# New places in a partition for the operands of TensorE in a two-layer cross-attention

## What was changed

Gaps (`step_over`) are laid between the buffers, and the two halves of the transposed context get rows of 128 instead of 120 elements, of which 120 are used. No instruction is added, removed or given another shape.

```diff
+        def step_over(name, size):
+
+            st.enter_context(nc.sbuf_tensor(name, [P, size // 4], F32))
+
...
         w0o_hi, w0o_lo = sb("w0o_hi", [P, DC, D], F32R), sb("w0o_lo", [P, DC, D], F32R)
+        step_over("gap_w1q", 320)
         w1q_hi, w1q_lo = sb("w1q_hi", [P, DC, E1], F32R), sb("w1q_lo", [P, DC, E1], F32R)
+        step_over("gap_w1v", 192)
         w1v_hi, w1v_lo = sb("w1v_hi", [P, DC, E1], F32R), sb("w1v_lo", [P, DC, E1], F32R)
         w1o_hi, w1o_lo = sb("w1o_hi", [P, EC, D], F32R), sb("w1o_lo", [P, EC, D], F32R)
+        step_over("gap_w1k", 320)
         w1k_sb = sb("w1k_sb", [P, DC, E1])
...
+        step_over("gap_xT", 352)
         xT_hi, xT_lo = sb("xT_hi", [P, DC, T], F32R), sb("xT_lo", [P, DC, T], F32R)
-        cT_hi, cT_lo = sb("cT_hi", [P, DC, CTX], F32R), sb("cT_lo", [P, DC, CTX], F32R)
+        cT_rows = [sb("cT_hi", [P, DC, P], F32R), sb("cT_lo", [P, DC, P], F32R)]
+        cT_hi, cT_lo = cT_rows[0][:, :, 0:CTX], cT_rows[1][:, :, 0:CTX]
         onehot = sb("onehot", [CTX, NEIGH, T], F32R)
         q0 = sb("q0", [P, TT, D])
+        step_over("gap_kv", 192)
         kv_hi, kv_lo = sb("kv_hi", [CTX, 2, D], F32R), sb("kv_lo", [CTX, 2, D], F32R)
...
         x1n = o0
+        step_over("gap_x1T", 416)
         x1T_hi, x1T_lo = sb("x1T_hi", [P, DC, T], F32R), sb("x1T_lo", [P, DC, T], F32R)
         oT_hi, oT_lo = x1T_hi, x1T_lo
+        step_over("gap_q", 320)
         q_hi = [sb(f"q_hi{n}", [P, 2, T], F32R) for n in range(2)]
         q_lo = [sb(f"q_lo{n}", [P, 2, T], F32R) for n in range(2)]
 
 
+        step_over("gap_k", 192)
         k_hi, k_lo = sb("k_hi", [P, EC, 2 * CTX], F32R), sb("k_lo", [P, EC, 2 * CTX], F32R)
         v_sb = sb("v_sb", [P, 2, E1])
...
+        step_over("gap_probs", 128)
         probs = [sb(f"probs{n}", [P, HG, CTX]) for n in range(4)]
         pT_sb = sb("pT_sb", [P, 2, HG, T])
         c_hi, c_lo = sb("c_hi", [P, EC, T], F32R), sb("c_lo", [P, EC, T], F32R)
```

## The computation

```python
# layer 0: 16 heads of 16, three neighbouring context rows for each token
q = split(rmsnorm(x, gamma_q) @ Wq.T)
kn = rmsnorm(ctx, gamma_kv); k = split(kn @ Wk.T); v = split(kn @ Wv.T)
mask = abs(ctx_pos - idx[:, :, None]) <= 1
w = where(mask, square(relu(q @ k.T / sqrt(hd))), 0)
x = x + ((w / max(w.sum(-1), 1e-6)) @ v) @ Wo.T
# layer 1: 16 heads of 64, softmax over all 120 context rows
normed = x * rsqrt(mean(x * x) + eps) * norm_w
q, k, v = split_heads(normed @ wq), split_heads(ctx @ wk), split_heads(ctx @ wv)
out = x + (softmax(q @ k.T) @ v) @ wo
```

## Baseline

| | |
|---|---|
| time, median of 3 runs | 1336.39 us (1336.13 to 1337.07) |
| profiled execution: its span (the trace gives no other time of it) | 1335.6 us |
| TensorE matmul busy | 1275.5 us (96%), 10,048 matmuls |
| TensorE weight load busy | 1148.3 us (86%), 10,048 loads |
| VectorE busy | 864.5 us (65%) |
| ScalarE busy | 931.2 us (70%) |
| GpSimd busy | 472.4 us (35%) |
| TensorE clock granted, tenths of full speed in 40 slices | 8 and 7 in the first two, 9 in all others |

### One profiled run, no edit

One profiled execution on the slowest core, in us unless ns is written; L12 is line 12 of the kernel. 1 busy time (PEld: TensorE's weight loads), 2 busy tenths in 40 slices (PEclk: granted clock), 3 DMA queues, 4 the chain that ended last, 5 costly groups with the idle time before them and its releaser, 6 DMA issues.

```text
span 1335.6 us, 30764 instructions
## 1 busy us (share of the span) xinstructions
PE 1275.5 (96%) x10048; PEld 1148.3 (86%) x10048; DVE 864.5 (65%) x1649; ACT 931.2 (70%) x3309; POOL 472.4 (35%) x555
## 2 busy tenths in 40 slices
PE   4899999999999999999999999999999999999997
PEld 3788889888889988889888889888889888889886
DVE  7567676667676666676666765676765676765663
ACT  4566866767766777766777766767766767767665
POOL 5243423343423334423344323334323434323422
PEclk8799999999999999999999999999999999999999
DMA  6011011110011100011100111100111100111000
GB/s 211 28 36 28 9 36 35 36 32 26 13 35 35 35 28 22 21 35 35 36 27 13 31 35 36 35 27 8 35 35 35 36 27 8 35 35 36 9 1 16
DMA packets 46636, 43.10 MB, mean 32 GB/s; under 512 B 11472, under 2 KB 45776, under 8 KB 46544
## 3 DMA queue, kind: packets, MB, share of 16 engines
q1 hardware_dynamic: 46544, 42.22, 10.4%
HBM read 33.82 MB, written 8.39 MB: 32 GB/s over the span
## 4 chain that ended last, share of the span: by engine, by line
PE 93%; ACT 2%; DVE 2%; issue 2%; DMA 0%; POOL 0%; SPq 0%; POOLq 0%; ACTq 0%; DVEq 0%
PE turn_ps L831 28%; PE turn_ps L991 13%; PE score_ps L831 13%; PE c_ps L975 10%; PE g_ps L917 9%; PE pT_ps L962 8%; PE g_ps L858 7%; PE g_ps L831 3%; PE turn_ps L882 2%; ACT pT_sb L459 1%; DMA idx_in<-in_idx 0%; DVE prod L630 0%; ACT probs L451 0%; ACT q_hi L443 0%; DVE w1v_lo L715 0%
## 5 line engine op out<-in xcount | busy, mean ns | idle before, releaser
L324 POOL TENSOR_TENSOR probs<-probs,rsum 128x480 f32<-128x480 f32 x256 | 253.1, 989 | 808.3 <-DVE rsum L679 808.3
L451 ACT ACTIVATE probs<-score_ps,neg_max 128x120 f32<-128x120 f32 x1024 | 356.2, 369 | 51.9 <-DVE neg_max L675 51.8
L443 ACT ACTIVATE q_hi<-turn_ps 128x512 fp32r<-128x512 f32 x128 | 76.6, 598 | 224.0 <-PE turn_ps L831 224.0
L451 ACT ACTIVATION_READ_ACCUMULATOR probs<-score_ps,neg_max 128x1 f32 x1024 | 220.5, 215 | 0.0
L962 PE MATMUL pT_ps<-ident,probs 128*120 128x128 f32 x1024 | 157.7, 276 | 28.7 <-ACT pT_sb L459 25.7
L675 DVE TENSOR_REDUCE neg_max<-score_ps 128x4 f32<-128x480 f32 x256 | 166.4, 650 | 17.6 <-PE score_ps L831 13.3
L459 ACT ACTIVATE pT_sb<-pT_ps 120x512 f32<-120x512 f32 x256 | 153.2, 599 | 30.7 <-PE pT_ps L962 29.0
L962 PEld LDWEIGHTS pT_ps<-ident,probs 128*120 128x120 f32 x1024 | 112.8, 137 | 65.2 <-POOL probs L324 48.1
L991 PE MATMUL turn_ps<-w1o_hi,c_hi 128*128 128x256 f32 x512 | 148.0, 289 | 1.9 <-DVE c_lo L576 1.4
L831 PE MATMUL turn_ps<-x1T_hi,w1q_hi 128*128 128x256 f32 x512 | 148.4, 290 | 0.0
L831 PE MATMUL score_ps<-k_hi,q_hi 128*128 128x240 f32 x512 | 145.1, 283 | 0.7 <-DVE q_lo L576 0.7
(11 more groups left out here) (107 smaller groups left out, 3329.6 us busy)
## 6 DMA issues: line engine op xcount, KB each, us to landing
xT_in<-in_xT SPq DMA_DIRECT2D x32, 256.0 KB, 2.7
x_in<-in_x SPq DMA_DIRECT2D x32, 256.0 KB, 3.3
out<-y SPq DMA_DIRECT2D x32, 256.0 KB, 2.2
ctxT_in<-in_ctxT SPq DMA_DIRECT2D x32, 120.0 KB, 2.4
ctx_in<-in_ctx SPq DMA_DIRECT2D x32, 120.0 KB, 3.4
idx_in<-in_idx SPq DMA_DIRECT2D x32, 120.0 KB, 3.5
v_sb<-in_w1v SPq DMA_DIRECT2D x1, 1024.0 KB, 7.8
w1q_raw<-in_w1q SPq DMA_DIRECT2D x1, 1024.0 KB, 10.0
```

The source lines that it names most:

```text
L324: pool.tensor_tensor(p, p, rsum[:, g % 4, :].unsqueeze(2).broadcast_to([P, HG, CTX]), ALU.mult).then_inc(norm_done, 1)
L443: act.activation(q_hi[k % 2][:, :, :].rearrange("p a n -> p (a n)"), turn_ps[BANK[f"q_{k}"]][:, :], ACT.Copy).then_inc(q_hi_done, 1)
L451: last = act.activation(probs[g % 4][:, h, :], score_ps[g % 2][:, h * CTX:(h + 1) * CTX], ACT.Exp, bias=neg_max[:, g % 4, h:h + 1], accum_ ...
```

## Expected

TensorE was taken to bound the kernel, with 93% of the chain that ended last. Terms of 9, 8, 3, 2 and 4 us made 26 us, of which 21 remained after waits: 1315 us, range 1288 to 1337.

## Measured

New time over old: 0.997, so close to no change.

The changed kernel takes 1331.93 us (median of 5 runs, 1331.38 to 1334.07), the kernel before in the same comparison 1337.07 us (1336.13 to 1338.05). The ratio is 0.997 with a 95% interval of 0.9957 to 0.9982: faster by 5 us, 0.2 to 0.4%. The profiled execution has a span of 1331.7 us where before had 1335.6.

What follows compares the result with a forecast made beforehand.

Steps and rivals of the forecast that it cites:

- the gathers: Term of the sum: 768 gather matmuls, 4 ns less each, 3 us on TensorE.
- the scores: Term of the sum: 1,536 score matmuls of 240 columns, brought from 112 to 107 ns, 8 us.
- the layer 1 queries: Term of the sum: 1,536 query matmuls, 6 ns less each, 9 us.
- the layer 0 queries: Term of the sum: 384 first-layer query matmuls, 6 ns less each, 2 us.
- a clash between weight load and moving stream: Reading of unequal TensorE holds: the clash depends on the distance between stationary and moving operands.
- The step that read the places: Operand distances mod 512: last product 192; queries, gathers and scores 0; first-layer query 160.
- 192 the other way: Nearly all operand pairs afterwards lie 320 apart, taken as mod 512 equivalent to the last product's 192, reversed.
- I expect the pace of the last product everywhere: Matmuls of 256 columns should reach the last product's 114 ns; queries had 120, gathers 118.
- The layer 1 values and the layer 0 keys and values: Term of the sum: value and kv products, by the same pace, an estimated 4 us.
- Its own stays: The last product (L991) should keep its own pace, 114 ns each, after the change.
- The fifth of the gain that waits for other engines were to take back: Waits for ScalarE and GpSimd, which keep their pace, take back about a fifth of 26 us, leaving 21.

## Looking back

### Why the prediction was right in its direction and four times too large

The main cause, outright: the pace of a matmul of 256 columns, each behind its own weight load, depends on the distance between its two operands mod 256, and the change brought three products to a distance of 64: the queries of layer 1 from 128, the gathers from 0 and the queries of layer 0 from 160. With TensorE alone, each stretch measured in one execution, distances 0, 128 and 160 take 119 to 120 ns for each matmul, and 64 takes 113 or 118. Counted from start to start in the kernel, the three products lost 5.0, 1.6 and 1.4 us; the last product took 2.6 us more and the scores 0.6, and TensorE lost 4.5 us in all.

Two real kernels bound what the largest term, the layer 1 queries, is worth. With their weight alone moved in the kernel before, to distance 64 at other places, the queries lost 5.1 us and the time went from 1336.9 us to 1334.4, about half of the change's gain. With their weight alone put back to its old distance in the changed kernel, the queries gave back 3.2 us, yet the time was 1333.55 us, so most of the gain stayed with the other moves together. No run moved the gathers' or the layer 0 queries' operands alone, so the shares of these two rest on the sums of starts, one execution of each kernel.

What was right. The prediction said that TensorE's hold on each matmul was the only thing the change could act on, that the unequal holds in the trace came from a clash between weight load and moving stream, and that it goes by the distance of the two. TensorE alone, with every other engine at rest, shows the same spread, and two places of the moving operand give the same paces at every distance but 64. How load and stream get in each other's way is not shown. That the direction came out right was in part luck, for the distances that the prediction reasoned from were wrong.

What failed, term by term, for 21 us were forecast and 5 came:

- The step that read the places. They were added up, and the sum went wrong at the small buffers of layer 0. The stationary operand of the last product, the model of the fast pace, was believed to lie 192 above its moving one, and the change to bring the others to 320, "192 the other way", where they would be as fast. In truth the last product lay at 320 already. The two are not alike: alone, 320 (64 mod 256) runs at 113 or 118 ns, 192 at 118 only. So the change aimed at the model's own distance by luck.
- "I expect the pace of the last product everywhere", that is 114 ns for each matmul of 256 columns. A distance of 64 has two steady paces, 113 and 118 ns, and which one a stretch takes depends on how it is entered. With the change 41 of the 128 stretches of the layer 1 queries ran at 114.5 ns or less, by the median distance between starts, and 87 between that and 118.5. The mean pace of these stretches went from 119.8 to 116.7: 5.0 us where 9 were forecast. The layer 0 queries gave 1.4 (2 forecast), the gathers 1.6 (3).
- The scores, forecast at 8 us, gave nothing (0.6 us more). They stream 240 columns, and alone such matmuls take 111.6 to 113.3 ns over all 16 distances, nowhere the 107 that the term assumed. Nor did the change bring them to one distance: their eight pairs of heads lie at distances 0, 64, 128 and 192 before and after. Their longer hold by column had been taken for a clash of places, and no distance takes it away. This is the largest term that failed.
- The layer 1 values and the layer 0 keys and values, forecast at 4 us, gave nothing (0.1 us more). They stream 512 columns, and alone those take 233 ns at the new distance and 232 to 234 at the old ones.
- "Its own stays", of the last product's pace. It took 2.6 us more though its places were not changed, in part because a stretch can take over the pace of what ran before it. Alone, a stretch that follows one at 118 directly runs at 118, and behind one at 113 at 113; in the changed kernel the last product directly behind queries had their pace in all 62 places. Before the change 122 of its 158 stretches ran at 114.5 ns or less, with the whole change 78 of 157, and with the queries' weight put back to its old distance and all else as changed 129 of 157. So part of the gain on the queries was paid back in the product behind them. Of the 2.6 us, putting the weight back returned 1.4; what made the rest is open.
- The fifth of the gain that waits for other engines were to take back was not taken: TensorE's starts drew together by 4.5 us and the span by 3.9, and of the 0.6 between, 0.5 lie ahead of the first matmul, which started at 12.1 us instead of 11.6.

What the runs leave open is which event ahead of a stretch picks 113 or 118 in the kernel. In the profiled execution the layer 0 queries ran at 113 in 16 of 31 stretches and at 118 in 15. With TensorE alone six matmuls of 240 columns turned one pace into the other, while six score matmuls of that width kept it in 62 of 63 places of the changed kernel. Nor is a pace always handed on: with the queries' weight alone moved in the kernel before, the last product ran at 118 directly behind queries at 113 to 115 in all 30 such places. There the two moving operands lay at different places, 256 and 128; whether that is the reason was not tested. Nor were the gathers, whose operands are 120 partitions deep, or stationary operands of 120 columns measured alone.

### What to carry to other kernels

Where TensorE bounds a kernel by short matmuls that each have a weight load of their own, read the pace from start to start and put it beside the operands' distance, taken from the compiled program and not from a sum; look at every slice that is read, too, since slices of one buffer can lie at different distances. Then measure the pace alone, for the very width of the moving operand, before moving anything: 256 columns were fastest at distance 64, 512 at 0, and 240 hardly differed. A fast stretch is no proof that its distance is fast everywhere: look at the same product in all its stretches, since a pace can be taken over from the stretch before. The effect is small, at most 6 ns in 120 here, and the change brought 0.2 to 0.4% of the time.

### What the runs showed of the hardware

- With a weight load of 128 columns before each matmul of 256, TensorE alone ran at 113.3 to 120 ns by the distance of its two operands in a partition, with a period of 256 bytes, at a mean granted clock of 1.0, the 2.4 GHz level. The Trainium skill, "TensorE: Matmul & The Clock Gate", section "Step-by-step: what each phase is for", says that TensorE reads through two independent ports, one for the streaming operand and one for the weight load. No run here shows the ports; the paces show that the places of the two operands together set the time.
- The Trainium skill, "TensorE: Matmul & The Clock Gate", section "Back-to-back issue gap", gives 262 cycles for 256 columns as the gap of an isolated matmul at 2.4 GHz, which makes 109 ns by division, an estimate. No stretch of 256 columns here, each matmul behind its weight load, came below 113.
- At distance 64 two steady paces exist side by side, 113 and 118 ns, each kept over 36 matmuls and, with the moving operand at the same place, handed on to a stretch directly behind (4.24 us behind 4.31, 4.41 behind 4.40; in the changed kernel in 62 of 62 places). From the moving operand at 256 to one at 128 the pace of 113 was not handed on in any of 30 places.
- Wide matmuls prefer other distances: of 512 columns, distance 0 takes 227 ns, 192 takes 228, 64 takes 233; with 256 columns distance 0 is among the slowest.
